# The second group's value tiles written to another PSUM bank, ahead of the output projection

**Profile.** One profiled execution on the slowest core, in us unless ns is written; L12 is line 12 of the kernel. 1 busy time (PEld: TensorE's weight loads), 2 busy tenths in 40 slices (PEclk: granted clock), 3 DMA queues, 4 the chain that ended last, 5 costly groups with the idle time before them and its releaser, 6 DMA issues.

```text
span 108.5 us, 2730 instructions; the slowest of 8 cores (107.8 to 108.5 us)
## 1 busy us (share of the span) xinstructions
PE 101.8 (94%) x996; PEld 73.0 (67%) x998; DVE 76.6 (71%) x284; ACT 70.5 (65%) x205; POOL 48.0 (44%) x91
## 2 busy tenths in 40 slices
PE   5999959999999999999999999999999999998990
PEld 2359845534867668785868776688687687766890
DVE  0486673995796599579759965976995788258651
ACT  5116825589789569666955975596696688932530
POOL 6326026729819714900873292068049044622000
PEclk9999999999999999999999999999999999999999
DMA  2889910000000000000000000000000000000002
GB/s 54 183 268 240 311 80 0 0 3 0 9 0 3 6 0 0 0 6 0 0 6 0 3 0 0 6 0 0 6 0 0 3 6 0 0 6 0 0 0 97
DMA packets 2317, 3.52 MB, mean 32 GB/s; under 512 B 384, under 2 KB 1408, under 8 KB 2304
## 3 DMA queue, kind: packets, MB, share of 16 engines
q1 hardware_dynamic: 2304, 3.34, 10.8%
HBM read 3.08 MB, written 0.26 MB: 31 GB/s over the span
## 4 chain that ended last, share of the span: by engine, by line
PE 76%; ACT 10%; DVE 8%; POOL 2%; issue 2%; ACTq 0%; POOLq 0%; DVEq 0%
PE bank L745 16%; PE bank L798 13%; PE bank L758 10%; PE bank L624 6%; PE bank L635 5%; ACT prob L350 5%; PE bank L817 5%; PE bank L648 5%; PE bank L688 4%; PE bank L626 3%; PE bank L625 3%; PE bank L723 3%; PE bank L630 2%; POOL rstd L243 1%; DVE xn L455 1%
## 5 line engine op out<-in xcount | busy, mean ns | idle before, releaser
L280 POOL TENSOR_SCALAR prob<-prob,rrec 128x128 f32<-128x128 f32 (+2 forms) x64 | 32.7, 532 | 34.1 <-DVE rrec L529 34.1
L350 ACT ACTIVATE prob<-bank,negm 128x128 f32<-128x128 f32 (+2 forms) x64 | 32.9, 531 | 8.9 <-DVE negm L523 8.9
L523 DVE CUSTOM_DVE_ANT_0 bank<-bank,mask 128x128 f32<-128x128 f32 (+2 forms) x64 | 29.6, 514 | 1.2 <-PE bank L745 1.0
L745 PE MATMUL bank<-k,q 64*128 64x128 f32 (+3 forms) x128 | 20.2, 446 | 0.3 <-DVE k L516 0.3
L798 PEld LDWEIGHTS bank<-pt,v 128*64 128x64 f32 x288 | 16.1, 137 | 5.4 <-issue 4.1
L798 PE MATMUL bank<-pt,v 128*64 128x128 f32 (+1 forms) x288 | 19.4, 288 | 0.0
L534 DVE COPY pt<-bank 128x384 f32<-128x384 f32 (+1 forms) x24 | 13.2, 596 | 3.0 <-PE bank L758 3.0
L745 PEld LDWEIGHTS bank<-k,q 64*128 64x128 f32 x128 | 10.9, 186 | 5.0 <-issue 4.3
L357 ACT ACTIVATE pt<-bank 128x384 f32<-128x384 f32 (+1 forms) x24 | 11.8, 528 | 3.4 <-PE bank L758 3.4
L758 PEld LDWEIGHTS bank<-ident,prob 64*128 64x128 f32 x320 | 11.0, 139 | 3.9 <-issue 2.7
L350 ACT ACTIVATION_READ_ACCUMULATOR prob<-bank,negm 128x1 f32 x64 | 13.4, 209 | 0.0
(11 more groups left out here) (72 smaller groups left out, 128.7 us busy)
## 6 DMA issues: line engine op xcount, KB each, us to landing
wqk<-w_qk SPq DMA_DIRECT2D x4, 256.0 KB, 6.5
wffn_i<-w_ffn SPq DMA_DIRECT2D x3, 192.0 KB, 4.8
wv<-w_v SPq DMA_DIRECT2D x2, 256.0 KB, 6.5
wo<-w_o SPq DMA_DIRECT2D x1, 512.0 KB, 8.3
xres<-x SPq DMA_DIRECT2D x2, 128.0 KB, 3.0
out<-xres SPq DMA_DIRECT2D x2, 128.0 KB, 1.7
bout<-b_out SPq DMA_DIRECT2D x1, 128.0 KB, 7.6
vec<-vectors SPq DMA_DIRECT2D x1, 1.0 KB, 4.7
```

Source lines behind the costliest of these rows:

```text
L280: last = pool.tensor_scalar(cols, cols, stat(rrec, s, i, h), 1.0, ALU.mult, ALU.mult)
L350: last = act.activation(prob[h][:, s % SLOTS, cols], b_s[s % SLOTS][h][:, cols], ACT.Exp, bias=stat(negm, s, i, h), scale=-1.0, accum_out= ...
L523: last = dve.tensor_tensor_reduce(tile, tile, mask[:, SEQ - P * (q + 1):], scale=-1.0, scalar=-MASKED, op0=ALU.add, op1=ALU.min, accum_out ...
L745: last = pe.matmul(b_s[s % SLOTS][h][:, block_cols(s, i)], q_sb[n % 2][half(h), q * P:(q + 1) * P], k_sb[n % 2][half(h), 0:(q + 1) * P], s ...
```

**Old kernel.**

| | before |
|---|---|
| median of 3 runs | 110.29 us (110.22 to 110.33) |
| the profiled execution | 110.36 us |
| its span on the slowest core | 108.5 us (cores 107.8 to 108.5) |
| busy: PE, DVE, ACT, POOL | 101.8 (94%), 76.6 (71%), 70.5 (65%), 48.0 (44%) us |
| chain that ended last | PE 76%, ACT 10%, DVE 8%, POOL 2%, issue 2% |
| granted TensorE clock | 1.00 on every core |

**Computes.**

```python
def ffn(x):                       # int8-like weights, scaled by 1/127
    return (silu(x @ wg.T) * (x @ wu.T)) @ wd.T

def attention(x):                 # causal, 16 heads of 64
    xn = layernorm(x) * gamma + beta
    q, k, v = split(xn @ w_qkv.T)
    return softmax(causal(q * 64**-0.5 @ k.T)) @ v @ w_out.T + b_out

x = x + 0.5 * ffn(layernorm(x))
x = x + attention(layernorm(x))
x = x + 0.5 * ffn(layernorm(x))
```

**Patch.** The value tile of pairs 0 to 3 goes to bank 0, the first bank of the next pair's first step, between that step's exponentials and its transposes. PE makes it after the keys and before the output projection; DVE copies it out between the reciprocals of the third step, and the transposes of the next pair's first step wait for that copy. On POOL, the rest of weight group 1 waits for DVE's `xa_lo`. In the last step ACT loads the Silu table two copies later, and PE does the last product with the values ahead of the residual.

```diff
+        b_v = bank[0]
@@ gpsimd
             pool.tensor_tensor(chunk(xa_lo, 0), chunk(xa_f, 0), chunk(xa_hi, 0).bitcast(FP32), ALU.subtract).then_inc(first_xa_lo_ready, 1)
+            pool.wait_ge(xa_lo_ready, 1)
             qk_weights_lo(1)
@@ scalar
             exponentials(3 * LAST + 2, 1)
-            load_table(ACT.Silu)
             copy_last_output(1)
             copy_probs(3 * LAST + 2)
+            load_table(ACT.Silu)
             copy_last_output(0)
@@ vector
             def copy_values(kt):
                 dve.wait_ge(values_done, kt + 1)
-                dve.tensor_copy(v_sb[:, 1, kt, :], b_o[:, :]).then_inc(values_copied, 1)
+                dve.tensor_copy(v_sb[:, 1, kt, :], b_v[:, :]).then_inc(values_copied, 1)
...
                 recips(3 * n + 5, 0)
+                if n < VROUNDS:
+                    copy_values(n)
                 recips(3 * n + 5, 1)
                 add_output(n)
-                if n < VROUNDS:
-                    copy_values(n)
@@ tensor, transpose_probs
                 pe.wait_ge(exps_ready, 2 * s + 2)
+                if s % 3 == 0 and 0 < s <= 3 * VROUNDS:
+                    pe.wait_ge(values_copied, s // 3)
@@ tensor, values
                 pe.wait_ge(wv_lo_ready, 1)
-                pe.wait_ge(out_added, kt + 1)
-                split_product(b_o[:, :], (xa_hi[:, rows], xa_lo[:, rows]), (wv_hi[:, :], wv_lo[:, :])).then_inc(values_done, 1)
+                pe.wait_ge(exps_ready, 2 * (3 * kt + 3) + 1)
+                split_product(b_v[:, :], (xa_hi[:, rows], xa_lo[:, rows]), (wv_hi[:, :], wv_lo[:, :])).then_inc(values_done, 1)
@@ tensor, pair_values
                     pe.wait_ge(early_v_ready, QT)
-                elif n <= VROUNDS:
-                    pe.wait_ge(values_copied, n)
                 else:
                     pe.wait_ge(out_added, n)
@@ tensor, main loop
                 if n + 2 < PAIRS:
                     keys(n + 2)
+                if n < VROUNDS:
+                    values(n)
                 pair_outputs(n)
                 if n + 2 < PAIRS:
                     queries(n + 2)
-                if n < VROUNDS:
-                    values(n)
@@ tensor, last step
             outputs(LAST, 1, b_sum[1], stop=True).then_inc(out_done, 1)
+            step_values(3 * LAST + 2, b_last[0], True, True).then_inc(pv_done, 1)
             residual(0)
-            step_values(3 * LAST + 2, b_last[0], True, True).then_inc(pv_done, 1)
             outputs(LAST - 1, 0, b_sum[0])
```

**Forecast.** TensorE was taken to bound the kernel from about 28 to 93 us. Pairs (1.1 us), start (0.15) and end (0.25) summed to 1.5 us, of which 1.35 was kept: 108.95 us, range 108.4 to 109.7.

**Outcome.** Run time went down by 1.6%.

| | before | after |
|---|---|---|
| median | 110.25 us (110.22 to 110.33, 4 runs) | 108.63 us (108.37 to 108.79, 4 runs) |
| ratio, with its 95% interval | | 0.9842 (0.9829 to 0.9854) |
| span on the slowest core | 108.5 us | 106.8 us (cores 106.1 to 106.8) |
| busy: PE, DVE, ACT, POOL | 101.8, 76.6, 70.5, 48.0 us | 100.6, 75.9, 70.0, 48.2 us |
| chain that ended last: PE, ACT, DVE, POOL | 76%, 10%, 8%, 2% | 80%, 1%, 9%, 6% |

The kernel became 1.6% faster. ScalarE (ACT) has nearly left the chain of waits, and TensorE (PE) fills more of it.

A forecast was written before the change was run, and what follows sets the result against it.

The forecast's parts named there:

- TensorE bounds the pairs: From about 28 to 93 us, what the change takes off TensorE in a pair comes off the span unless another engine steps in.
- A plain pair saves 0.34 us: Pairs 1 and 3: value tile right behind the key projection takes 0.69 us without a gap, instead of 0.10 plus 0.93 us.
- In pairs 0 and 2 ScalarE's weight rounding: Rounding between query copy and turned-probability copy becomes the limit: pair 0 saves 0.34 us in the sum, pair 2 only 0.10.
- At the start: With POOL held back, VectorE's rounding falls from 1.33 to near 0.4 us; the earlier key copy brings only about 0.15 us.
- At the end: TensorE waited 0.27 us for ScalarE's output copy behind the table load; afterwards the transposes end last, worth 0.25 us.
- The sum: Pairs 1.1 us, with start and end 1.5 us in all; 1.35 kept, since a wait of pairs may be refilled.
- The feared way to a slower kernel: Transposes need VectorE's value copy and delayed reciprocal; 0.5 us lost in each of four pairs gives 110.8 us; slower 0.05.

**Why the prediction was right, and where its terms were off.**

The change took the kernel from 110.25 to 108.63 us; 108.95 was forecast, in a range of 108.4 to 109.7. The main cause is the new place on TensorE of the value tile (128 tokens of the values of heads 8 to 15) in pairs 0 to 3: right behind the key projection, in a bank that is free there, where it used to stand last in the pair behind VectorE's addition. With that part of the change alone the kernel took 109.19 us, a ratio of 0.9893 (0.9876 to 0.9911). The bank alone doesn't make it: with the tile in the new bank but at its old place, the kernel took 112.35 us, because the next transposes then waited 0.83 us in each of four pairs for VectorE's copy of the tile. The new place in the old bank wasn't run.

**TensorE bounds the pairs, so what is taken off it there comes off the span.** Right. The stretch between two pairs' value products fell from 9.76 to 9.25 us in pairs 1 and 3, and the shift stayed through pairs 4 and 5, which the change doesn't touch.

**A plain pair saves 0.34 us: 0.10 of issue, and 0.24 because the tile's matmuls run on behind the keys.** Right in kind, short in size: it saves 0.51 us. The 0.34 us came as forecast (the tile fell from 0.93 to 0.69 us and the gap ahead of it went). The rest is two short stretches that the forecast missed, and that the tile now covers. The output products took 0.96 us and take 0.89; the trace puts 0.24 us of idle time ahead of their weights down to ScalarE's copy of the output, which no run tested by itself. The first query product took 0.32 us and takes 0.23. Here the wait is for VectorE's key copy out of the bank that the queries reuse: with the keys in another bank, and the tile where it was, that product took 0.23 us in pairs 4 and 5, and each of them became 0.09 us shorter. In pairs 0 to 3 of that kernel nothing came through, since the tile still waited for the addition. So the query products' wait and the tile's wait stood one behind the other, and the move took both.

**In pairs 0 and 2 ScalarE's weight rounding, now squeezed between the query copy and the copy of turned probabilities, becomes the limit.** Right. ScalarE's copy of the turned probabilities began 0.49 us behind VectorE's in pair 0, TensorE waited 0.39 us, and these pairs kept 0.2 and 0.04 us of the saving; 0.33 and 0.10 had been forecast (0.55 less 0.2 us is 0.35 for the first). With the rounding moved ahead of the query copy, into ScalarE's idle time, the kernel took 107.55 us, 1.1 us less than with the change as made. More was saved in these pairs and more given back than forecast, and the errors nearly cancelled. Together the pairs gave 1.25 us, against 1.1 in the sum.

**At the start, letting POOL's subtraction for weight group 1 wait for VectorE's `xa_lo` brings 0.15 us through an earlier key copy and the first maxima.** This step was wrong in its way. VectorE's rounding did fall, from 1.33 to 0.29 us, but the first maxima stood 2.77 us behind the same ScalarE instruction with and without the wait: they wait for the first scores, and those weren't ready earlier. The traces of all eight cores show about 0.1 us gained later on, most of it in the scores behind pair 0's transposes (2.25 to 2.26 us against 2.31 to 2.34), by a cause that stays open; the times with and without the wait (108.63 and 108.76 us) don't separate.

**At the end, the table load out of the way of the output copy is worth 0.25 us.** Right, and a little short: 0.34 us in the traces (8.90 to 8.56 us from pair 6 to the last normalisation). Moving the load alone gave a ratio of 0.9979 (0.9969 to 0.9989). The forecast went by the 0.27 us for which the output product stood idle, which was too small a measure: the gap from the start of the transposes to the start of the output product fell by 0.35 us, from 1.08 to 0.73.

**The sum.** The terms gave 1.5 us, and 0.15 was held back for a refilled wait. The traces give 1.25 + 0.09 + 0.34 = 1.68 us, and the medians 1.62. The forecast would have been nearer without holding anything back. That 108.95 us came within 0.32 us of the result is in part luck, as the plain pairs were set too low and pairs 0 and 2 too high. The feared way to a slower kernel, a wait of the transposes for the value copy, didn't come true at the new place: VectorE's copy ended at 35.52 us in pair 0 and the transposes began at 36.31. It did happen with the tile in the new bank at its old place.

**What to carry to other kernels.**

A piece of work that needs nothing fresh is worth most where its engine would next have to wait for others' copies, and least at the end of a round, where the next step needs its own copy. When an engine's last result moves closer to the next step, look at what a second engine still does in between: here one ScalarE operation of 0.62 us, standing behind a copy when it could stand ahead of it, cost 1.1 us in the times and 1.0 us in the traces. Count gains as distances between the same two instructions, by core, and not as differences of spans.

**What the runs showed of the hardware.**

- VectorE's rounding of 128x256 from SBUF to SBUF took 1.33 to 1.35 us beside one POOL subtraction of 1.27 us, which had begun 0.08 us before it, and ended 0.14 us after that subtraction; with POOL idle it took 0.29 us. This reads as a wait for the whole subtraction and not as a slower pace. The Trainium skill's "SBUF — State Buffer", section "SBUF: two separate sides", says that VectorE, when it runs in a mode that uses two ports, and GpSimd share a port pair that the instruction which starts first holds whole, while the other is blocked. The trace agrees; which mode the rounding ran in, it doesn't show.
- The table load took 1.28 us. The Trainium skill's "ScalarE: Activation LUTs", section "What ACT_TABLE_LOAD costs", gives about 1283 ns for the load, which agrees, and about 1380 ns for a drain with it. That drain isn't seen here: before the change ScalarE's last exponential was over at 93.28 us, the load began at 93.30, and the next activation at 94.59. The measurement decides.
- The profile's releaser can be the wrong engine where two were waited for: it put the 0.39 us before the scores down to VectorE's copies, and moving a ScalarE operation took the wait away. By the code the scores need only the first of the three copies on each engine: VectorE's first had ended at 37.50 us, and the copy that ended just before the scores (38.13 us) was its second. ScalarE's first copy had ended at 37.91 us and TensorE's next weight load began at 38.13; what filled those 0.2 us isn't known.
